# Order of the indirect DMAs in the last layer of a graph network: five gathers of the group ahead, then five scatters of this group, in place of one by one

**Profiler page.** How to read it: one execution, slowest core, us unless ns; L and a number is a source line. 1 busy time by engine, 2 the same in 40 slices (tenths; PEclk the granted TensorE clock), 3 DMA queues, 4 the chain that set the end, 5 groups by cost and what they waited for, 6 DMA issues and landing times.

```text
span 20569.0 us, 336007 instructions
## 1 busy us (share of the span) xinstructions
PE 16939.3 (82%) x72708; PEld 13162.0 (64%) x72708; DVE 9378.9 (46%) x32252; ACT 7800.3 (38%) x22046; POOL 15056.8 (73%) x15653
## 2 busy tenths in 40 slices
PE   8999999988888888666666667888888888788875
PEld 5777777778888887555555545555555555555553
DVE  7888888842222222666666652222222222222223
ACT  5666666643333333222222223333333333333332
POOL 6777777767777777777777767777777777777774
PEclk9999999965555555555556555555555555555555
DMA  2112111111111111222222222222222222222223
GB/s 45 40 40 41 40 32 27 27 21 17 17 17 17 17 17 17 41 41 41 41 41 41 41 56 76 76 76 76 76 76 77 77 76 76 76 76 76 76 76 114
DMA packets 1790671, 1045.48 MB, mean 51 GB/s; under 512 B 1164959, under 2 KB 1569664, under 8 KB 1790466
## 3 DMA queue, kind: packets, MB, share of 16 engines
q1 hardware_dynamic: 1241538, 593.18, 11.5%
q0 software_dynamic: 520000, 415.40, 11.5%
q10 hardware_dynamic: 29088, 36.42, 0.5%
HBM read 940.90 MB, written 102.47 MB: 51 GB/s over the span
## 4 chain that ended last, share of the span: by engine, by line
PE 42%; POOL 19%; DMA 18%; issue 14%; DVE 3%; DVEq 2%; ACT 1%; POOLq 0%; SPq 0%; ACTq 0%
PE ps L737 14%; DMA xs<-rows,idx 9%; POOL xs L618 9%; DMA arena<-flows,idx 7%; POOL flows L652 6%; PE ps L1022 5%; PE ps L892 4%; POOL arena L635 4%; PE ps L749 4%; PE ps L1020 3%; PE ps L982 3%; PE ps L724 3%; PE ps L838 2%; DVE arena L1624 1%; PE ps L1043 1%
## 5 line engine op out<-in xcount | busy, mean ns | idle before, releaser
L618 POOL DMA_INDIRECT xs<-rows,idx x6250 | 5937.3, 950 | 1940.8 <-issue 1798.9
L618 POOL DMA_INDIRECT xs<-in_x,idx x3125 | 2950.6, 944 | 1278.7 <-issue 1238.8
L652 POOL DMA_INDIRECT flows<-arena,back_idx x3125 | 3076.5, 984 | 966.8 <-issue 947.0
L635 POOL DMA_INDIRECT arena<-flows,idx x3125 | 3034.8, 971 | 987.7 <-issue 898.0
L1452 DVE TENSOR_TENSOR S<-ps,S 32x64 f32 (+1 forms) x1875 | 395.4, 211 | 5853.6 <-PE ps L1030 3629.3
L737 PE MATMUL ps<-w,arena 65*128 65x256 f32 x6250 | 2896.8, 650 | 0.0
L846 PEld LDWEIGHTS ps<-onehot,arena 128*128 128x128 f32 (+1 forms) x12500 | 2693.6, 327 | 0.2 <-issue 0.2
L846 PE MATMUL ps<-onehot,arena 128*128 128x64 f32 (+1 forms) x12500 | 2646.3, 409 | 0.0
L737 PEld LDWEIGHTS ps<-w,arena 65*128 65x128 f32 x6250 | 1997.8, 332 | 654.3 <-DVE arena L1498 198.8
L892 PE MATMUL ps<-ident,xs 128*64 128x128 f32 x6250 | 1404.2, 406 | 666.7 <-DMA xs<-rows,idx 665.4
L1171 ACT ACTIVATE arena<-iota,rel 128x64 f32<-128x64 f32 x6250 | 1628.1, 335 | 219.5 <-issue 218.7
(11 more groups left out here) (187 smaller groups left out, 25219.1 us busy)
## 6 DMA issues: line engine op xcount, KB each, us to landing
dst_row<-in_dst_tp SPq DMA_DIRECT2D x1250, 160.0 KB
arena<-in_src_tp SPq DMA_DIRECT2D x625, 320.0 KB
xs<-rows,idx POOLq DMA_INDIRECT x6250
arena<-in_featT SPq DMA_DIRECT2D x625, 80.0 KB
xs<-in_x,idx POOLq DMA_INDIRECT x3125
arena<-flows,idx POOLq DMA_INDIRECT x3125
flows<-arena,back_idx POOLq DMA_INDIRECT x3125, 2.1
idx<-in_src SPq DMA_DIRECT2D x2500, 2.5 KB
```

The costliest lines, as they stand in the source:

```text
L618: pool.indirect_dma_start(xs[:, slot, t * w:(t + 1) * w], None, rows[layer][:, :], bass.IndirectOffsetOnAxis(ap=idx[:, slot, t:t + 1], axi ...
L635: pool.indirect_dma_start(xs3[:, slot, at:at + hi - lo], None, flows[slot // 2][:, :], bass.IndirectOffsetOnAxis(ap=idx[:, slot, t:t + 1], ...
L652: pool.indirect_dma_start(flows[slot // 2][:, :], bass.IndirectOffsetOnAxis(ap=back_idx[:, slot, t:t + 1], axis=0), held(slot)[:, t, :], N ...
```

**Timings so far.**

- median of 3 runs: 20559.26 us (20554.41 to 20560.58)
- profiled execution, its own time: 20570.84 us
- its span in the profile: 20569.0 us
- PE busy: 16939.3 us (82%)
- DVE busy: 9378.9 us (46%)
- ACT busy: 7800.3 us (38%)
- POOL busy: 15056.8 us (73%)
- mean granted clock of TensorE: 0.629

**Task.**

```python
past, future = edge_index[0], edge_index[1]            # source, target of each edge
x_past, x_future = x[past], x[future]
flow_fwd = mlp(concat([x_future, x_past, edge_attr]))  # 80 -> 64 -> 32, relu
fwd_agg  = segment_sum(flow_fwd, future)               # targets are sorted
flow_bwd = mlp(concat([x_past, x_future, edge_attr]))
bwd_agg  = segment_sum(flow_bwd, past)                 # sources are in random order
x = layernorm(x + mlp(concat([fwd_agg, bwd_agg])))
```

**Patch.** In `both`, the loop that issued a gather of the group ahead and then a scatter of the current group, five times, becomes two loops: five gathers, then the wait for the current group, then five scatters. Number, size, tables and semaphores of the DMAs stay as they are, as do the first gathers and the last three groups' scatters. (The comparison of sources is on ScalarE in both kernels.)

```diff
@@ -684,11 +684,11 @@
                 ahead = turn.near(lead)
                 source_free(ahead)
                 mine, theirs = order(turn.ring(3)[0]), order(ahead.ring(3)[0])
-                for k in range(T):
-                    source(ahead, theirs[k], first)
-                    if k == 0:
-                        ready(turn)
-                    scatter(turn, mine[k])
+                for t in theirs:
+                    source(ahead, t, first)
+                ready(turn)
+                for t in mine:
+                    scatter(turn, t)
                 pool.sem_inc(retired, 1)
```

**After the run.** New time over old: 0.9966, so close to no change.

| | before | after |
|---|---|---|
| median of 7 runs | 20559.26 us (20554.41 to 20566.17) | 20488.49 us (20485.96 to 20494.79) |
| ratio to before | | 0.9966, 95% interval 0.9954 to 0.9977 |
| profiled execution, span | 20569.0 us | 20489.0 us |
| L635 (gathers) busy, 3,125 issues | 3034.8 us | 2989.2 us |
| L652 (scatters) busy, 3,125 issues | 3076.5 us | 3057.8 us |

The account below looks back on a forecast made before the run. GpSimd's indirect DMA issues were taken as the bound. Some 115 us from fewer changes of kind plus 5 us at the layer's end made 120 us saved, hence 20,440 us, range 20,395 to 20,560.

Parts of the forecast that it names:

- the 120 us: Whole predicted saving: about 115 us from fewer changes of kind in the loop, plus about 5 us at the layer's end.
- traffic or neighbours: Quieter rival, in the loop: longer issues come from DMA traffic, not alternation; only the end's 5 us remain, 20,554 us.
- That GpSimd is the bound: Where the change acts, GpSimd's indirect DMA issues set the pace, ten about 12.8 us; TensorE's transposes wait for gathers.
- That a change of kind costs, and so ten changes cost five times what two cost: Loop: each gather/scatter change costs about 0.023 us; eight fewer a group save 0.19 us, over 622 groups some 115 us.
- a flat price: Forecast for runs of two and three: each change of kind costs 0.023 us, all else free; about 20,468 us.
- The end's 5 us: Layer's end: the last gather is issued four places earlier, so the last groups move up by about 5 us.
- That no new wait arises: Loop: a gather five issues (6.3 us) behind its scatter still needn't wait; the current group's wait only gains slack.
- The way to the slower side: Loop: bunched scatters land after over 6.3 us, stalling GpSimd 0.5 us a group, about 20,750 us; slower had chance 0.13.

Follow-up runs that it names:

- run 958: Not a follow-up run: in "second in a run 958 to 960/973", 958 to 960 ns is the duration of a second consecutive gather, 973 of a second scatter.

**Why the direction was right and the gain only 71 of the 120 us.**

**The main cause.** GpSimd's issues set the pace of the last layer, and an indirect DMA that follows two or more of its own kind is issued faster than one that alternates: 945 against 968 ns for a gather, 958 against 976 for a scatter. With five and five instead of one and one, ten issues take 9.61 us instead of 9.72, and over 622 groups the busy time of gathers and scatters fell from 6111.3 to 6047.0 us, 64.3 us. With scatters put ahead of gathers every place in a run kept its duration to the nanosecond, though it stood at another moment against all other engines; with VectorE's comparison of targets left out, the two orders still lay 83 us apart. So it is the order of the kinds, not traffic or neighbours. Some 10 us more came from the layer's start (4.7) and end (5.3): with only these two groups in the new order, the layer's stretch shrank by 11.4 us, in one execution. Together that is the 74.3 us by which the layer got shorter in the traces; the whole kernel, by the medians, took 71 us less.

**That GpSimd is the bound: right.** In the loop of the changed kernel every gather or scatter starts 0.30 to 0.32 us after the one before it ends, and all but three do in the kernel before; in both TensorE waited for gathers (125.5 and 120.7 us ahead of its transposes in 1,000 us). The time from group to group fell by 0.11 us (12.777 to 12.666), as much as a group's issues lost.

**That a change of kind costs, and so ten changes cost five times what two cost: the step that failed.** The prediction took 0.023 us for each issue that follows one of the other kind, and saved eight of these a group, 0.19 us, 115 us in all. The direction was right, but the term came to 0.107 us by the medians and 64 us in all. A small part of the miss is the reading of the scatter: its 0.982 us was a mean, which the issues beside VectorE's comparison had raised over a median of 0.976. With the medians, 0.023 and 0.018 us, eight changes would still have been 0.164 us and 102 us in all. The first issue of a run pays 43 ns (gather) or 27 ns (scatter) over the third, more than the 23 and 18 ns that each alternating one pays, and the second still pays 14 or 15 ns: 99 ns for two changes, against 205 for ten. With runs of two and three, four changes a group instead of ten, the price of ten issues fell by 9 ns only and the kernel took 20542.38 us, ratio 0.9994 (0.9985 to 1.0004) to the kernel before; a flat price would have given 20,468. The prediction had the price of alternation and of the middle of long runs, and took the difference for the price of a change; it had no row of a first issue after a run, and that is the term that it mis-sized.

**What makes a first issue dear stays open.** It acts as if an issue of one kind, or two, pushes out something that the other needs, with the full loss after two; but this picture doesn't say why alternation has two forms, 968/976 and 982/962 ns. The Trainium skill, "Advanced Engine Details and Errata", section "Sequencer Memory", gives GpSimd's cores an instruction cache of 16 KB in lines of 256 B; code of the two kinds that displaces each other there could look like this, but no run here shows what is displaced. The waits and semaphore increments that stand ahead of each gather are not it: the third to fifth gather of a run have them too and take 945 ns. Those at the head of a group aren't either: with runs of two and three, a run that starts in the middle of a group starts just as dear (988 and 985 ns).

**The end's 5 us: right** (27.9 us from the loop's last scatter to the layer's last before, 22.6 after). The start's stall of 4.7 us, which the prediction didn't name, added as much: the layer's first scatter waited for its group while the gathers behind it, which needed nothing, stood in line; with the five gathers first the time is used.

**That no new wait arises: right.** The way to the slower side was a scatter that takes over 6.3 us to land, with its slot's next gather five issues behind it. The scatters whose landing the profile shows landed in 2.1 us by the median and 3.4 at most, and no gather stood longer than the usual 0.30 us. From the end of `add_held` to the group's first scatter the median is now 13.8 us instead of 3.9. With the five scatters issued ahead of the five gathers one sees what this slack is worth: same cheap issues, but 166 of 611 groups waited for `add_held`, 74.8 us in all, and it took 20576.71 us, ratio 1.0011 (1.0001 to 1.0021).

**The issues that VectorE lengthens.** In the loop of the changed kernel 176 issues took over 1,060 ns (175 scatters, 1 gather), before 155 (123 scatters, 32 gathers), and each of them overlapped VectorE's comparison of 64x640 targets. Without the comparison no scatter took over 995 ns, and the changed kernel took 20446.33 us, 42 us less; the kernel before without it took 20529.02 us, 30 us less. So the comparison took some 8 us of what the order gives: with it the busy time of gathers and scatters fell by 64 us, without it by 72. The prediction had no term for this. How an issue is lengthened can be read from the ends: of the 764 issues that overlap the comparison in the changed kernel 242 are longer than usual, and they end 0.82 to 0.87 us after the comparison (195, where it began 0.10 to 0.41 us ahead of the issue) or 0.12 us after it (47, where it began 0.31 to 0.46 us into it). That agrees in kind with the Trainium skill, "SBUF — State Buffer", section "SBUF: two separate sides", by which GpSimd can't write descriptors while VectorE holds the port pair that they share in a two-port mode; whether this comparison runs in such a mode no run here shows. By that page the loser is blocked for the whole instruction. Here the exclusion shows from both sides: the lengthened issues wait until the comparison ends, and 103 of the 625 comparisons took over 0.56 us, up to 0.79, nearly all where they began 0.46 to 0.69 us into an issue or just ahead of one. But the other 522 issues that overlap a comparison keep their usual length within 20 ns, so only parts of an issue seem to need the port.

**What to carry to other kernels.**

Where GpSimd's indirect DMAs follow each other without a wait, their order is a cost of its own: put gathers and scatters in runs as long as the buffers allow (by the medians, an issue in a run of two gathers is 6 ns dearer than alternating, in a run of three 5 ns cheaper, in a run of five 12 ns), and put first the kind that waits for nothing. Before that, measure how far each wait is from binding over many groups, not one: the same issues with the scatters first lost 74.8 us in waits, more than the 70.1 us that they won. And don't price a pattern from its two extremes; the first issue after a change is dearer than an alternating one.

**What the hardware showed that was not expected.**

- The price of an indirect DMA's issue depends on the issues before it: alternating 968/976 ns (gather/scatter), first after two or more of the other kind 987/985, second in a run 958 to 960/973, third and later 945/958, with 0.30 us before each.
- Alternation has two forms with the same sum. Entered from a run of gathers, as in the kernel before, it ran at 968/976 ns for the whole loop; entered from five scatters, in the kernel with only the start and end grouped, at 982/962 ns. One kernel shows the second form. So the last two issues alone don't set the price.
- A comparison on VectorE of 0.55 us lengthens an issue of GpSimd by up to 0.33 us (1,312 ns, where that place's median is 985), but only if it begins 0.10 to 0.41 us ahead of the issue or 0.31 to 0.46 us into it (changed kernel); the issue then ends a fixed time after the comparison, about 0.83 to 0.86 or 0.12 us. A comparison that begins 0.46 to 0.69 us into an issue is lengthened itself, to 0.79 us at most. Left out, it gave 42 us with grouped and 30 us with alternating issues.
